# Attention softmax: score copies with the bias added on VectorE, exponentials per head on ScalarE

### What is the reference?

```python
scores = jnp.einsum('bthd,bshd->bhts', q, k * scale)
scores = scores + attn_bias[:, None, None, :]
pad = jnp.where(memory_key_padding_mask, 0.0, -jnp.inf).astype(scores.dtype)
scores = scores + pad[:, None, None, :]
attn = jax.nn.softmax(scores, axis=-1)
ctx = jnp.einsum('bhts,bshd->bthd', attn, v)
x = x + jnp.tanh(g_xattn[0]) * out      # out = ctx @ out_w.T + out_b
# then: layernorm, top-1 routing to 8 experts, two matmuls per expert, gated residual
```

### What does the change do?

The bias and padding of the keys no longer enter the scores by a matmul with ones. A matmul in the head spreads them over 128 partitions (`bias_wide`), and VectorE adds them as it copies the scores from PSUM, which ScalarE did. The row maximum is written negated. GpSimd's subtraction of it and VectorE's reduction for the sums are gone: ScalarE takes one exponential per head, 16 per tile, with the maximum as bias and the sum as a second output. These are put between the other copies in four parts of four heads for each tile.

```diff
# TensorE
-                        pe.matmul(sc[q][:, mm, 0:QK], ones_r[:, :], bias_parts[:, batch, :],
-                                  start=True, stop=False, skip_group_check=True)
                         last = three(sc[q][:, mm, 0:QK], qT, KB, lambda z: z[:, m, t * P:(t + 1) * P],
-                                     lambda z: z[:, batch, m, :], False, True)
+                                     lambda z: z[:, batch, m, :], True, True)
# head, once
+                elif what == "side":
+                    pe.wait_ge(sides_made, 1)
+                    last = pe.matmul(bank[:, 0:BATCH * KEYS], ones[0:1, :], few[0:1, 200:200 + BATCH * KEYS],
+                                     start=True, stop=True)
# VectorE
+                def scores_out(t, q):
...
+                    dve.wait_ge(sc_full[q], g * 2 + (t + 1))
+                    half = s[p][:, t, q * 2 * QK:(q + 1) * 2 * QK]
+                    dve.tensor_tensor(half.rearrange("p (m h k) -> p m h k", m=2, h=QH),
+                                      sc[q][:, :, 0:QK].rearrange("p m (h k) -> p m h k", h=QH),
+                                      bias_wide[:, batch, :].unsqueeze(1).unsqueeze(1).to_broadcast([P, 2, QH, KEYS]),
+                                      ALU.add).then_inc(scores_ready, 1)
...
-                                      ALU.max).then_inc(max_ready, 1)
+                                      ALU.max, negate=True).then_inc(max_ready, 1)
...
-                    dve.tensor_reduce(den[p][:, t, :], s[p][:, t, :].rearrange("p (h k) -> p h k", h=HEADS), AX,
-                                      ALU.add).then_inc(den_ready, 1)
-                    dve.wait_ge(den_ready, g * 2 + (t + 1))
                     dve.reciprocal(rden[p][:, t, :], den[p][:, t, :]).then_inc(rden_ready, 1)
# VectorE, body
                 pt_lower(0)
+                scores_out(0, 0)
                 pt_lower(1)
+                scores_out(0, 1)
                 pt_lower(2)
+                scores_out(1, 0)
+                xnT_lower(0)
+                scores_out(1, 1)
+                xnT_lower(1)
                 row_max(0)
-                xnT_lower(0)
-                xnT_lower(1)
+                ctx_lower(0)
                 row_max(1)
-                ctx_lower(0)
                 pt_lower(3)
-                sums(0)
                 pt_lower(4)
                 q_lower(0)
                 if has(I, 2):
                     stats_of_x(num(I, 2), (I[0] + 1, I[1]))
+                sums(0)
                 q_lower(1)
# GpSimd
-                    pool.tensor_tensor(st, st, mx[p][:, t, :].unsqueeze(2).to_broadcast([P, HEADS, KEYS]),
-                                       ALU.subtract).then_inc(s_shifted, 1)
# ScalarE
-                    act.activation(half.rearrange("p (m k) -> p m k", m=2), sc[q][:, :, 0:QK],
-                                   ACT.Copy).then_inc(scores_ready, 1)
...
-                    act.activation(s[p][:, t, :], s[p][:, t, :], ACT.Exp).then_inc(exp_ready, 1)
+                    for part in parts:
+                        if part == 0:
+                            act.wait_ge(max_ready, g * 2 + (t + 1))
+                        for h in range(part * HEADS // EXP_PARTS, (part + 1) * HEADS // EXP_PARTS):
+                            keys_of = s[p][:, t, h * KEYS:(h + 1) * KEYS]
+                            last = act.activation(keys_of, keys_of, ACT.Exp, bias=mx[p][:, t, h:h + 1],
+                                                  accum_out=den[p][:, t, h:h + 1])
+                        if part == EXP_PARTS - 1:
+                            last.then_inc(exp_ready, 1)
# ScalarE, body (the four scores_out calls are gone)
                 ctx_upper(0)
-                exponentials(0)
+                exponentials(0, [0])
                 pt_upper(3)
+                exponentials(0, [1])
                 h2T_copy(0)
+                exponentials(0, [2])
                 pt_upper(4)
                 q_upper(0)
                 h2T_copy(1)
-                exponentials(1)
+                exponentials(0, [3])
+                exponentials(1, [0, 1])
                 q_upper(1)
+                exponentials(1, [2])
                 ctx_upper(1)
+                exponentials(1, [3])
+                gate_exponentials()
                 normalise_x()
-                gate_exponentials()
```

More of the change, by code:

```diff
@@ L156 @@
 EARLY = ([("wT", 1, c) for c in range(DC)] + [("cx", b, 0) for b in range(BATCH)] + [("bias", 0, 0)]
-         + [("wT", 0, c) for c in range(DC)] + [("k", m, 0) for m in range(DC)])
+         + [("wT", 0, c) for c in range(DC)] + [("k", m, 0) for m in range(DC)] + [("side", 0, 0)])
 LATE = ([("wT", 2, c) for c in range(DC)] + [("v", b, 0) for b in range(BATCH)] + [("gw", 0, 0)]
@@ L178 @@
 GATE_STEPS, ROUTE_STEPS = 6, 3
+EXP_PARTS = 4
 POOL_CONSTS = 10
@@ L234, in flamingo_block @@
         tgbo = A("tgbo", [P, D])
-        bias_parts = A("bias_parts", [P, BATCH, QK], F32R)
+        bias_wide = A("bias_wide", [P, BATCH, KEYS])
         keys = A("keys", [2, 2, BATCH])
@@ L357, in flamingo_block @@
         max_ready = sem("max_ready")
-        s_shifted = sem("s_shifted")
+        bias_spread = sem("bias_spread")
         exp_ready = sem("exp_ready")
-        den_ready = sem("den_ready")
         rden_ready = sem("rden_ready")
@@ L799, in dispatch @@
                     send()
-                return shift, divide, scale_x, base, count, mix, scale_row, dispatch, fields, send
+                return divide, scale_x, base, count, mix, scale_row, dispatch, fields, send
             def body(I, batch, batch1):
-                shift, divide, scale_x, base, count, mix, scale_row, dispatch, *_ = stages(I, batch, batch1)
-                shift(0)
-                shift(1)
+                divide, scale_x, base, count, mix, scale_row, dispatch, *_ = stages(I, batch, batch1)
                 divide(0)
@@ L817, in tail @@
             def tail(last, after, end):
-                shift, divide, _, base, count, mix, scale_row, dispatch, *_ = last
-                shift(0)
-                shift(1)
+                divide, _, base, count, mix, scale_row, dispatch, *_ = last
                 divide(0)
@@ L827, in tail @@
                 base(1)
-                _, _, _, base_after, count, mix, scale_after, dispatch, *_ = after
+                _, _, base_after, count, mix, scale_after, dispatch, *_ = after
                 base_after(0)
@@ L850, in _ @@
             before, start = head_bodies(stages)
[L851 to L854, removed]
+            before[1]()
+            divide, scale_x, *_ = start
             divide(0)
@@ L960, in pt_upper, with exponentials @@
                     act.activation(PT[0][:, j, :], tp[bank][:, :], ACT.Copy).then_inc(pt_hi, 1)
-                def scores_out(t, q):
+                def exponentials(t, parts=range(EXP_PARTS)):
                     if not has(I, 0):
                         return
-                    act.wait_ge(sc_full[q], g * 2 + (t + 1))
-                    half = s[p][:, t, q * 2 * QK:(q + 1) * 2 * QK]
-                    act.activation(half.rearrange("p (m k) -> p m k", m=2), sc[q][:, :, 0:QK],
-                                   ACT.Copy).then_inc(scores_ready, 1)
[L970 to L973, removed]
-                    act.activation(s[p][:, t, :], s[p][:, t, :], ACT.Exp).then_inc(exp_ready, 1)
+                    for part in parts:
[7 more added lines that the diff above has]
+                            last.then_inc(exp_ready, 1)
                 def xnT_upper(j):
@@ L1027, in gate_exponentials @@
                         act.activation(ex[:, :, :], lm[:, :, :], ACT.Exp).then_inc(gate_exp, 1)
-                return pt_upper, scores_out, exponentials, xnT_upper, h2T_copy, ctx_upper, q_upper, normalise2, normalise_x, gate_exponentials
+                return pt_upper, exponentials, xnT_upper, h2T_copy, ctx_upper, q_upper, normalise2, normalise_x, gate_exponentials
             def body(I, batch, batch1):
-                pt_upper, scores_out, exponentials, xnT_upper, h2T_copy, ctx_upper, q_upper, normalise2, normalise_x, gate_exponentials = stages(I, batch, batch1)
+                pt_upper, exponentials, xnT_upper, h2T_copy, ctx_upper, q_upper, normalise2, normalise_x, gate_exponentials = stages(I, batch, batch1)
                 pt_upper(0)
-                scores_out(0, 0)
                 pt_upper(1)
-                scores_out(0, 1)
                 pt_upper(2)
-                scores_out(1, 0)
                 normalise2(0)
-                scores_out(1, 1)
                 xnT_upper(0)
@@ L1050, in body @@
                 h2T_copy(1)
-                exponentials(1)
+                exponentials(0, [3])
+                exponentials(1, [0, 1])
                 q_upper(1)
+                exponentials(1, [2])
                 ctx_upper(1)
+                exponentials(1, [3])
+                gate_exponentials()
                 normalise_x()
-                gate_exponentials()
```

(64 more changed lines are left out.)

### Where does the old version spend its time?

One profiled execution on the slowest core, in us unless ns is written; L12 is line 12 of the kernel. 1 busy time (PEld: TensorE's weight loads), 2 busy tenths in 40 slices (PEclk: granted clock), 3 DMA queues, 4 the chain that ended last, 5 costly groups with the idle time before them and its releaser, 6 DMA issues.

```text
span 1147.9 us, 20415 instructions
## 1 busy us (share of the span) xinstructions
PE 1100.8 (96%) x6912; PEld 1004.8 (88%) x6912; DVE 672.7 (59%) x1179; ACT 517.5 (45%) x789; POOL 320.4 (28%) x398
## 2 busy tenths in 40 slices
PE   6899999999999999889999999999999999999996
PEld 6689999999999998788888989998989999998895
DVE  5477777777777776535356743356633363336673
ACT  5465556656565564422334523225423323323551
POOL 5345666666666665420001000010000010001000
PEclk9999999999999999869999999999999999999999
DMA  9841222222222211135226462227342234225640
GB/s 332 299 147 56 74 80 88 73 74 91 70 74 76 91 51 45 45 119 190 88 75 239 150 213 75 76 84 241 131 167 74 75 96 150 75 75 177 218 140 17
DMA packets 66364, 135.18 MB, mean 118 GB/s; under 512 B 4059, under 2 KB 4201, under 8 KB 66213
## 3 DMA queue, kind: packets, MB, share of 16 engines
q1 hardware_dynamic: 61317, 120.31, 30.9%
q0 software_dynamic: 4720, 12.83, 2.9%
q10 hardware_dynamic: 176, 0.07, 0.0%
HBM read 101.42 MB, written 34.49 MB: 118 GB/s over the span
## 4 chain that ended last, share of the span: by engine, by line
PE 88%; DVE 2%; issue 2%; ACT 2%; POOL 1%; DMA 1%; ACTq 0%; POOLq 0%; DVEq 0%; SPq 0%
PE acc L1820 12%; PE sc L1820 12%; PE sc L1822 12%; PE sc L1821 12%; PE acc L1822 12%; PE acc L1821 12%; PE tp L1846 3%; PE sc L1871 1%; PE tp L1820 1%; PE tp L1822 1%; PE tp L1821 1%; PE tp L1886 1%; PE tp L1920 1%; PE sc L1827 1%; PE tp L2113 1%
## 5 line engine op out<-in xcount | busy, mean ns | idle before, releaser
L1165 ACT ACTIVATE hid<-sc,b1T 128x320 f32<-128x320 f32 (+2 forms) x169 | 88.2, 524 | 310.6 <-PE sc L1822 238.0
L872 POOL DMA_INDIRECT out_dram<-xr x27 | 26.9, 998 | 608.2 <-DVE xr L1720 602.6
L1657 DVE CAST hidT1h<-hid 128x256 fp32r<-128x256 f32 (+2 forms) x64 | 24.7, 385 | 139.6 <-ACT hid L1165 133.0
L960 ACT ACTIVATE PTh<-tp 128x512 fp32r<-128x512 f32 x80 | 47.2, 593 | 107.3 <-PE tp L1846 107.3
L720 POOL TENSOR_TENSOR s<-s,rden 128x1232 f32<-128x1232 f32 x32 | 72.0, 2252 | 37.4 <-DVE rden L1426 37.4
L711 POOL TENSOR_TENSOR s<-s,mx 128x1232 f32<-128x1232 f32 x32 | 72.3, 2262 | 34.0 <-DVE mx L1377 33.8
L1820 PE MATMUL acc<-xnTl,WqTh 128*128 128x256 f32 x256 | 74.9, 293 | 1.6 <-DVE xnTl L1434 1.6
L1821 PE MATMUL acc<-xnTh,WqTl 128*128 128x256 f32 x256 | 72.5, 283 | 0.0
L1822 PE MATMUL acc<-xnTh,WqTh 128*128 128x256 f32 x256 | 72.4, 283 | 0.0
L1370 DVE TENSOR_TENSOR PTl<-tp,PTh 128x512 fp32r<-128x512 f32 x80 | 54.4, 689 | 29.2 <-ACT PTh L960 27.7
L1657 DVE CAST hidT0h<-hid 128x256 fp32r<-128x256 f32 (+2 forms) x64 | 24.7, 386 | 74.1 <-ACT hid L1165 74.1
(11 more groups left out here) (292 smaller groups left out, 3634.4 us busy)
## 6 DMA issues: line engine op xcount, KB each, us to landing
raw_w<-in_L_ffn_w_dram SPq DMA_DIRECT2D x64, 1024.0 KB, 6.4
dispatched_rows<-row SPq DMA_DIRECT2D x1, 10320.0 KB, 32.7
xr<-dispatched_rows SPq DMA_DIRECT2D x7, 1290.0 KB, 7.7
x_in<-in_x_dram SPq DMA_DIRECT2D x16, 512.0 KB, 4.6
row<-in_x_dram SPq DMA_DIRECT2D x16, 512.0 KB, 3.8
out_dram<-row SPq DMA_DIRECT2D x16, 512.0 KB, 2.8
raw_w<-in_L_xattn_Wkv_w_dram SPq DMA_DIRECT2D x2, 1024.0 KB, 8.7
b2b<-in_L_ffn_b_dram SPq DMA_DIRECT2D x8, 256.0 KB, 4.5
```

The costliest lines, as they stand in the source:

```text
L872: pool.indirect_dma_start(out_flat, bass.IndirectOffsetOnAxis(ap=xr[odd][:, b, C_TOK:C_TOK + 1].bitcast(I32), axis=0), xr[odd][:, b, 0:D], ...
L960: act.activation(PT[0][:, j, :], tp[bank][:, :], ACT.Copy).then_inc(pt_hi, 1)
L1165: act.activation(dst, up_out(j, k, h, alone), ACT.Relu, bias=b1T[:, bass.ds(col + j, 1)]).then_inc(hid_made, 2 // parts_of(k))
L1657: dve.tensor_copy(hi, hid_of(j, k)).then_inc(hid_hi, 1)
```

### How long did it take before?

| what | value |
|---|---|
| median of 3 runs | 1139.96 us (1138.97 to 1143.5) |
| profiled execution | 1149.61 us, span 1147.9 us |
| TensorE matmul busy | 1100.8 us, 96% |
| VectorE / ScalarE / GpSimd busy | 672.7 / 517.5 / 320.4 us |
| TensorE's share of the chain that ended last | 88% |
| from 200 to 250 us: TensorE / VectorE / ScalarE / GpSimd busy | 49.49 / 37.72 / 30.10 / 33.44 of 50 us |

### What did the forecast say?

TensorE was taken to bound the attention stage, about 27 us per group. About 18 us of removed matmuls would hardly be kept; ScalarE's late second query eviction costs 35, 65 or 100 us, taken as plus 50: 1190 us, range 1145 to 1245.

### What happened to the run time?

The kernel now needs 7.9% more time.

The changed kernel takes 1232.53 us (1231.29 to 1233.67, four runs) against 1141.16 us: ratio 1.0787, 95% interval 1.0757 to 1.0817. It is 91 us slower. It is smaller than 91 us because the profiled execution of the kernel before took 1149.61 us, more than the median.

A forecast was written before the change was run, and what follows sets the result against it.

The forecast's parts named there:

- The removed matmuls are hardly kept: Attention stage, TensorE: eight bias matmuls fewer save 1.1 us per group, about 18 us in sixteen, not expected to be kept.
- The price of a short exponential: ScalarE: 77 columns take about 0.27 us, handing out the sum may add 0.05 to 0.2 us; a little over 0.3 taken.
- The place of the damage: Twelve exponentials ahead of ScalarE's second query eviction delay the gate matmuls' bank by about 2.3, 4 or over 6 us.
- The size: Whole kernel: plus 50 us, predicted 1190 us, with chance 0.78 of being slower.
- a little over 0.3 us, hence plus 50: Last step: the price taken per short exponential on ScalarE, and the loss for the whole kernel drawn from it.
- the prediction's own scale: Second query eviction, times sixteen groups: 0.27, 0.35 or 0.45 us per exponential cost 35, 65 or 100 us.
- ordinary groups: The delay per group at the second query eviction was multiplied by sixteen, with no separate term for head or tail.
- the short exponentials overlap to 0.17 us or less each: ScalarE then keeps up and part of the 18 us stays, about 1128 us; chance of faster 0.13.
- ScalarE's list is too long as a whole: Rival for the reordering: the wait ahead of the gate moves in full, time above 1210 us; no chance given.
- the price is the sums alone: Rival on ScalarE: without read-outs the step is 0.25 us, the gate wait below 1 us, 1145 to 1175 us; no chance given.
- the copies on VectorE cost something of their own: Rival on VectorE's score copies with bias: with the old softmax, above 1155 us, reordered above 1160 us; no chance given.

### Why was the prediction right on the side and the cause, and too low on the size?

**Main cause.** ScalarE's softmax became 32 short exponentials per group, each with an instruction that reads its sum, 0.34 us apart: 11 us per group where two wide exponentials took 2.5 us. Twelve of them stand directly ahead of the eviction of the second query, and until it and VectorE's lower half behind it are done TensorE may not write the gate logits into the bank. TensorE waits 2.85 us there in each body (a body is one pass through the engines' lists; twelve like bodies make up the middle of the attention stage, with 34.2 us of this wait), and the clock falls to half behind it. With the same instructions in another order, the eviction ahead of these twelve, the kernel took 1170.69 us instead of 1232.53, the body 27.87 us instead of 32.70 (27.31 before), and the granted clock was 1.00 in all twelve bodies.

**The removed matmuls are hardly kept: right.** The prediction said that of 1.1 us of bias matmuls per group hardly anything would stay, since the score banks come free through VectorE's copies. The stretch from the first transposes to the first attention matmul went from 6.79 to 6.46 us. But TensorE's wait there is at the transpose banks: it waits for VectorE's lower-half copies, between which the score copies stand (5.5 us in the twelve bodies, 0.5 before), and not at the score banks.

**The price of a short exponential: nearly right, partly by luck.** Forecast was "a little over 0.3 us", from 0.27 us for the exponential, worked out from the lengths of rows, and 0.05 to 0.2 us for handing out the sum, for which there was no row. Measured is 0.34: 0.25 us for the exponential and 0.09 us for the read-out. Without the sums the step was 0.25 us and the kernel took 1207.35 us. The rows of 77 columns are 359 ns long and not 270, but they overlap, so that the step came out near the forecast. The Trainium skill (ScalarE: Activation LUTs, section Rules for kernel authors) budgets about 0.3 us per activation and 0.83 ns per element, an estimate of 0.36 us for 77 columns. The 359 ns of the rows agree with it.

**The place of the damage: right.** The prediction named the second query eviction and the gate matmuls behind it, and said 4 us per group for a step of 0.35 us. The stretch with the wait ahead of the gate grew by 3.09 us per body; another 0.88 us came in the two queries and the transposes between them, which the prediction did not name. That the sum, 3.97 us, meets the 4 us so closely is luck.

**The size: too low, plus 91 us instead of plus 50.** The step that failed is the last, "a little over 0.3 us, hence plus 50". By the prediction's own scale 0.34 us was worth about 60, and sixteen times 3.97 us are 63.5. The term that was left out is the clock: after the wait it falls to 0.50, for almost 7 us in the body looked at, and gate and projection take 10.36 us instead of 8.62, 1.74 us per body. That it is the clock was shown by putting twelve matmuls whose results nothing reads into the wait: gate and projection fell to 8.41 us and the kernel to 1213.98 us, with the wait as long as before, and the granted clock was 1.00 from the gate to the body's end in nine of the twelve bodies, where without them it was in none. The Trainium skill (TensorE: Matmul & The Clock Gate, section What's actually happening) has the gated clock as the default state, which activity releases. These two traces agree in the bodies looked at, with 0.50 behind the idle stretch and 1.00 behind the filled one.

Head and tail, which the prediction counted as ordinary groups (four of the sixteen, 15.9 us), cost 21.9 us. The first like body begins 14.3 us later, and 7.6 us more pass between the last and the experts. The 7.6 us are one wait: all 32 exponentials of the last group stand together ahead of the last context eviction, 11.0 us instead of 2.3, and the projection waits 9.35 us instead of 1.92. In the head the first 32 stand together but for four copies, and the first group's transposes begin 6.6 us later. With the old softmax and the copies on VectorE, head and tail were 4.0 and 0.1 us longer, so most of the 21.9 us belongs to the exponentials; how the head's 14.3 us divide was not taken further.

The sum over the profiles: waits 12 x 3.97 = 47.6, clock 12 x 1.74 = 20.9, the stretch up to the first attention matmul 12 x -0.33 = -4.0, head 14.3, tail 7.6, experts -4.7, together 81.7 of 81.9 us.

**Rivals.** That the short exponentials overlap to 0.17 us or less each did not come: they overlap, but to 0.25 us and 0.34 with the sum. That ScalarE's list is too long as a whole fell with the reordered run. That the price is the sums alone is not borne out by the run without them: 1207.35 us is still 5.5% above before, and TensorE still waits ahead of the gate, although a part of that time is in waits which VectorE's sums bring. That the copies on VectorE cost something of their own is open for the old softmax (1177.01 and 1173.89 us in two orders, each with a new wait); in the changed kernel the wait ahead of the gate is ScalarE's, as the reordered run shows.

### What carries over to other kernels?

Before a wide instruction is cut into many, multiply the step between short ones, read-out included, by how many stand ahead of the next eviction that the busiest engine waits for; an engine that is half idle on average can still be late at that one place. When the forecast has the matrix engine idle for some microseconds, add the matmuls behind the wait at half clock, and look at the lists of the head and the tail for themselves, as their order is another.

### What did the hardware show that was not expected?

The clock's cost did not follow the length of the wait. In the changed kernel the stretch with the wait ahead of the gate takes 5.23 to 5.31 us in all twelve bodies, but from the gate to the end of the body the granted clock averages 0.69 in seven of them (10.9 to 11.0 us) and 0.82 in five (9.4 to 9.7 us). In the kernel before it falls too, in five of twelve bodies, with no wait ahead of the gate's matmuls of 8 columns; windows of one such projection:

```profile
160.00:162.50 2.50, 2.50 (x23) 2.32 (x21) 1.38 (x4) 1.81 (x4) 2.22 (x5) 1.00 0.00 0
162.50:164.50 2.00, 2.00 (x6) 1.61 (x6) 1.50 (x7) 0.65 (x2) 1.18 (x1) 0.57 0.02 4
164.50:166.00 1.50, 1.50 (x5) 1.14 (x4) 1.47 (x3) 0.00 (x0) 0.56 (x3) 0.50 0.00 0
```

Such a projection takes 7.55 us instead of 5.95. With 22 matmuls of 128 columns put ahead of the gate of the changed kernel no body had it, and every projection took 5.91 or 5.92 us. What makes the clock fall in some bodies and not in others is open.
